# Opening reordered, five weight units split earlier, gelu results kept in PSUM

### What is the reference?

```python
x = x + xattn(layernorm(x), ctx)        # softmax(q k^T) v, ctx is 512 x 256 per entry
x = x + attn_block(layernorm(x))
x = x + ffn(layernorm(x))
# attn_block: Q, K, V = layernorms of three projections; phi = tanh(. @ Wf + bf) + 1
#             num = phiQ @ (phiK * score)^T V, den = phiQ @ sum(phiK * score)
#             a = layernorm(num / den) * ga + ba
#             out = a + (gelu(a @ W1 + b1) @ W2 + b2) + x          # W1 512 x 2048, W2 2048 x 512
# ffn:        sinkhorn gates (8 rounds), top-k tokens for each of 8 experts (512 x 512)
```

### What does the change do?

The constants are laid out anew and loaded in two parts. The first weight unit comes in two loads. The idle matmuls of the opening go from 18, 3, 8 to 16, 2, 7. The key-bias sums move behind the XK unit, tile by tile, and the softmax bias takes two VectorE operations in place of three a tile. Cross attention's splits of units 3, 5 and 6 take other places. The low halves of 6 and 17 to 21 go to GpSimd, those of 23, 26 and 29 to VectorE. Units 17 to 21 are split inside the attention, and TensorE makes the second tile's product by queries (`by_queries(1)`) ahead of the first early MLP product. Gelu writes to PSUM in place; the high half of its result is made by ScalarE, with up to one weight split between the two, and `split_behind` has one rule.

```diff
-POOL_UNITS = {1, 2, 3, 4, 5, 7, 8, 10, 12, 14, 15, 16} | {u for u in range(20, U_EXP) if u % 3 == 2}
+POOL_UNITS = {1, 2, 3, 4, 5, 6, 7, 8, 10, 12, 14, 15, 16, 17, 18, 19, 20, 21}
...
 def split_behind(u):
-    if u < 3:
-        return U_MLP + 4 + u
-    return splittable(U_W1[u]) if u >= 6 else U_MLP + 3 + 2 * u
+    return splittable(U_W1[u])
...
-            unit(0)
+            sp.dma_start(stage[:, 0, 0:UNIT // 2], d["weights"][0][:, 0:UNIT // 2]).then_inc(in_first, 16)
+            sp.dma_start(stage[:, 0, UNIT // 2:UNIT], d["weights"][0][:, UNIT // 2:UNIT]).then_inc(in_unit[0], 16)
...
             for u in range(4, 8):
                 unit(u)
-                if u == 6:
-                    row_part(0)
+            row_part(0)
+            sp.dma_start(cst[:, CONST_SPLIT:CONST_WIDTH], d["consts"][:, CONST_SPLIT:CONST_WIDTH]).then_inc(in_late, 16)
...
-            lows(4)
+            lows(3)
+            low_part(pool, 4, 0)
             rsqrt("x1", 0)
+            low_part(pool, 4, 1).then_inc(lo_pool, 1)
+            done[0] = 5
             lows(5)
-            low_part(pool, 7, 0)
+            low_part(pool, 6, 0)
             rsqrt("x1", 1)
-            low_part(pool, 7, 1).then_inc(lo_pool, 1)
-            done[0] = 8
+            low_part(pool, 6, 1).then_inc(lo_pool, 1)
+            done[0] = 7
+            lows(7)
             rsqrt("q", 0)
             rsqrt("k", 0)
             lows(8)
@@ -463,9 +466,11 @@
             rsqrt("v", 0)
             lows(15)
             rsqrt("v", 1)
-            lows(16)
-            for t in range(T):
-                rsqrt("o", t)
+            lows(17)
+            rsqrt("o", 0)
+            lows(19)
+            rsqrt("o", 1)
+            lows(21)
...
+            cross_probs(0)
             highs(3)
-            cross_probs(0)
             probs_copy(0)
...
-            highs(4)
+            highs(5)
             attended_copy(1)
             attended_high(1)
-            highs(5)
+            highs(6)
             norm_high("x1", 0)
...
-            highs(16)
+            highs(17)
             key_features(1)
-            highs(17)
+            highs(19)
             second_blocks(1)
+            highs(20)
             norm_high("o", 0)
+            highs(21)
...
-                if u >= 2:
-                    act.wait_ge(g_ready, u - 1)
+                h1 = bank(H1_BANKS[u % 4])
                 for o in range(2):
                     f = 2 * u + o
-                    ins = act.activation(g32[:, u % 2, o, :], bank(H1_BANKS[u % 4])[:, o * TOK:(o + 1) * TOK], ACT.Gelu,
-                                         bias=b1c[:, f:f + 1])
+                    part = h1[:, o * TOK:(o + 1) * TOK]
+                    ins = act.activation(part, part, ACT.Gelu, bias=b1c[:, f:f + 1])
                 ins.then_inc(g_raw, 1)
+                if u < MLP_UNITS - 1:
+                    highs(min(done[0], split_behind(u)))
+                act.wait_ge(g_raw, u + 1)
+                if u >= G_SLOTS:
+                    act.wait_ge(unit_mm, U_W2[u - G_SLOTS] + 1)
+                act.copy(gT[:, u % G_SLOTS, 0], split(h1, 2)).then_inc(g_high, 1)
...
-            dve.wait_ge(s0_mm, 1)
             for t in range(T):
-                dve.tensor_reduce(s0[:, t:t + 1], bank(S0_BANKS[t])[:, 0:2], AX, ALU.add).then_inc(s0_ready, 1)
-            dve.wait_ge(s0_ready, T)
-            for t in range(T):
-
+                s0 = bank(S0_BANKS[t])[:, 2:3]
+                dve.wait_ge(s0_mm, t + 1)
+                dve.tensor_reduce(s0, bank(S0_BANKS[t])[:, 0:2], AX, ALU.add).then_inc(s0_ready, 1)
                 dve.wait_ge(sc_mm, t + 1)
-                after(edge(dve.tensor_reduce(amax[:, t, 0:1], bank(6 + t), AX, ALU.max)))
-                after(edge(dve.tensor_tensor(amax[:, t, 1:2], amax[:, t, 0:1], s0[:, t:t + 1], ALU.add)))
-                dve.tensor_tensor(abias[:, t:t + 1], s0[:, t:t + 1], amax[:, t, 1:2], ALU.subtract)\
+                after(edge(dve.tensor_reduce(amax[:, t:t + 1], bank(6 + t), AX, ALU.max, negate=True)))
+                dve.wait_ge(s0_ready, t + 1)
+                dve.scalar_tensor_tensor(abias[:, t:t + 1], amax[:, t:t + 1], s0, s0, ALU.subtract, ALU.add)\
                     .then_inc(abias_ready, 1)
...
-                dve.wait_ge(g_raw, u + 1)
-                if u >= G_SLOTS:
-                    dve.wait_ge(unit_mm, U_W2[u - G_SLOTS] + 1)
-                after(edge(dve.tensor_copy(gT[:, u % G_SLOTS, 0], g32[:, u % 2])))
-                dve.tensor_tensor(gT[:, u % G_SLOTS, 1], g32[:, u % 2], gT[:, u % G_SLOTS, 0].bitcast(fp32), ALU.subtract)\
-                    .then_inc(g_ready, 1)
+                dve.wait_ge(g_high, u + 1)
+                dve.tensor_tensor(gT[:, u % G_SLOTS, 1], split(bank(H1_BANKS[u % 4]), 2),
+                                  gT[:, u % G_SLOTS, 0].bitcast(fp32), ALU.subtract).then_inc(g_ready, 1)
                 lows(split_behind(u))
...
-            keep_clock(18)
+            keep_clock(16)
             pe.wait_ge(in_ident, 16)
             x_transposes("x", 0, xn)
-            keep_clock(3)
+            keep_clock(2)
             x_transposes("x", 1, xn)
-            keep_clock(8)
+            keep_clock(7)
             for u in range(2):
                 stationary(U_XQ + u, [q_bank(2 * u + o) for o in range(2)], xT, both_ready("x") if u == 0 else lambda l, k: None,
                            BY_PART)
 
-            def by_key_bias(chunks):
-
-                for t in range(T):
-                    for k in chunks:
-                        for l in range(2):
-                            ins = pe.matmul(bank(S0_BANKS[t])[:, 0:2], qT[:, l, k, tile_cols(t)], bk_pair[:, k, :],
-                                            start=(k == 0 and l == 0), stop=(k == DC - 1 and l == 1))
-                return ins
-
+            def by_key_bias(t):
+
+                for k in range(DC):
+                    for l in range(2):
+                        ins = pe.matmul(bank(S0_BANKS[t])[:, 0:2], qT[:, l, k, tile_cols(t)], bk_pair[:, k, :],
+                                        start=(k == 0 and l == 0), stop=(k == DC - 1 and l == 1))
+                ins.then_inc(s0_mm, 1)
+
+            pe.wait_ge(qT_lo, 2)
+            stationary(U_XK, [banks[:, XK_BANKS][:, o, 0:TOK] for o in range(2)], qT, lambda l, k: pe.wait_ge((qT_hi, qT_lo)[l], k + 1), BY_INPUT)
             pe.wait_ge(vec_pairs, 1)
-            pe.wait_ge(qT_lo, 2)
-            by_key_bias(range(2))
-            stationary(U_XK, [banks[:, XK_BANKS][:, o, 0:TOK] for o in range(2)], qT, lambda l, k: pe.wait_ge((qT_hi, qT_lo)[l], k + 1), BY_INPUT)
-            by_key_bias(range(2, DC)).then_inc(s0_mm, 1)
+            by_key_bias(0)
             for n in range(CTXT_PARTS):
                 pe.wait_ge(in_ctxT[n], 16)
             pe.wait_ge(aT_ready, 1)
             for t in range(T):
+                if t == 1:
+                    by_key_bias(1)
...
+            by_queries(1)
             early_product(0, 0, whole_product)
-            by_queries(1)
...
-                        pe.wait_ge(g_raw, u - 3)
+                        pe.wait_ge(g_ready, u - 3)
```

More of the change, by code:

```diff
@@ L58 @@
 _at = 0
-for _name, _width in [("ident", P), ("block_mask", KVW), ("off_batch", TOK), ("head_of_row", H), ("row_to_feature", P),
-                      ("row_is_bc", BC * DC), ("same_batch", P), ("slot_code", P), ("token_id", 1), ("probe_mask", HC),
-                      ("ones", P), ("bias_sign", 1), ("bias_low", 1)]:
+for _name, _width in [("ident", P), ("block_mask", KVW), ("ones", P), ("bias_sign", 1), ("bias_low", 1),
+                      ("off_batch", TOK), ("head_of_row", H), ("row_to_feature", P), ("row_is_bc", BC * DC),
+                      ("same_batch", P), ("slot_code", P), ("token_id", 1), ("probe_mask", HC)]:
     CONST_COLS[_name] = (_at, _at + _width)
@@ L64 @@
 CONST_WIDTH = _at
+CONST_SPLIT = CONST_COLS["off_batch"][0]
 ROWS = ["gq", "gk", "gv", "betav", "ga", "ba"]
@@ L170, in build @@
         sv = place(T * DC * KVW).rearrange("p (t c w) -> p t c w", t=T, c=DC)
-        g32 = place(W).rearrange("p (s f q) -> p s f q", s=2, f=2)
         DENSE_PRODUCTS = DENSE * T
@@ L190, in build @@
         minus_half = sb("minus_half", [P, 1])
-        s0 = sb("s0", [P, T])
-        amax = sb("amax", [P, T, 2])
+        amax = sb("amax", [P, T])
         abias = sb("abias", [P, T])
@@ L274, in build @@
         in_rows = [sem(f"in_rows{n}") for n in range(ROW_PARTS)]
-        in_ident, in_const, in_cols, in_bias = (sem(n) for n in ("in_ident", "in_const", "in_cols", "in_bias"))
+        in_ident, in_const, in_late, in_cols, in_bias = (sem(n) for n in ("in_ident", "in_const", "in_late", "in_cols", "in_bias"))
+        in_first = sem("in_first")
         in_ctx, in_ctxT = [sem(f"in_ctx{t}") for t in range(T)], [sem(f"in_ctxT{n}") for n in range(CTXT_PARTS)]
@@ L307, in build @@
         early_mm, early_ready, early_T, h1_mm = sem("early_mm"), sem("early_ready"), sem("early_T"), sem("h1_mm")
```

(14 more changed lines are left out.)

### What does the profiler show before the change?

How to read it: one execution, slowest core, us unless ns; L and a number is a source line. 1 busy time by engine, 2 the same in 40 slices (tenths; PEclk the granted TensorE clock), 3 DMA queues, 4 the chain that set the end, 5 groups by cost and what they waited for, 6 DMA issues and landing times.

```text
span 189.3 us, 2750 instructions; the slowest of 8 cores (185.6 to 189.3 us)
## 1 busy us (share of the span) xinstructions
PE 170.6 (90%) x1022; PEld 133.8 (71%) x1022; DVE 118.8 (63%) x248; ACT 78.7 (42%) x142; POOL 55.7 (29%) x57
## 2 busy tenths in 40 slices
PE   7999979797999998986989997999249999999993
PEld 2589626485789976876969897888137888887641
DVE  1644064888896664775650999983495656557913
ACT  2263327361575905451125992570661513121220
POOL 1255050686265527730150083526001010000000
PEclk9999888999999999997999999999966999999999
DMA  4899999999956353630003263689999000000003
GB/s 127 247 235 338 380 313 302 254 360 261 284 199 206 87 206 111 213 123 0 0 2 114 83 211 89 216 259 320 326 347 338 35 0 0 0 0 3 0 0 111
DMA packets 9101, 31.72 MB, mean 168 GB/s; under 512 B 1144, under 2 KB 1528, under 8 KB 8832
## 3 DMA queue, kind: packets, MB, share of 16 engines
q1 hardware_dynamic: 9088, 31.55, 52.5%
HBM read 31.02 MB, written 0.52 MB: 167 GB/s over the span
## 4 chain that ended last, share of the span: by engine, by line
PE 64%; DVE 15%; DMA 7%; ACT 5%; issue 4%; SPq 3%; POOL 0%; DVEq 0%
PE banks L1146 26%; PE banks L1114 8%; DMA stage<-in_weights 7%; PE banks L1361 6%; DVE ring L352 5%; PE banks L1082 5%; PE banks L1086 3%; PE banks L1238 2%; DVE gT L982 2%; PE banks L1492 2%; SPq L407 2%; DVE gT L981 2%; ACT ring L490 2%; DVE bn_all L710 1%; PE banks L1225 1%
## 5 line engine op out<-in xcount | busy, mean ns | idle before, releaser
L358 POOL TENSOR_TENSOR ring<-stage,ring 128x512 fp32r<-128x512 f32 x32 | 44.5, 1416 | 53.7 <-ACT ring L490 53.7
L490 ACT CAST ring<-stage 128x1024 fp32r<-128x1024 f32 x35 | 36.1, 1057 | 4.5 <-DMA stage<-in_weights 4.5
L1146 PE MATMUL banks<-ring,xT 128*128 128x512 f32 x144 | 37.0, 399 | 0.0
L1146 PE MATMUL banks<-ring,gT 128*128 128x512 f32 x96 | 26.1, 425 | 6.1 <-DVE gT L982 6.1
L1146 PEld LDWEIGHTS banks<-ring,xT 128*128 128x128 f32 x144 | 26.2, 188 | 6.2 <-issue 1.2
L352 DVE TENSOR_TENSOR ring<-stage,ring 128x1024 fp32r<-128x1024 f32 x20 | 26.2, 1322 | 3.3 <-ACT ring L490 3.0
L1146 PEld LDWEIGHTS banks<-ring,gT 128*128 128x128 f32 x96 | 19.0, 206 | 10.5 <-DVE gT L982 6.5
L1114 PE MATMUL banks<-xT,ring 128*128 128x256 f32 x168 | 21.5, 284 | 1.0 <-DVE ring L352 1.0
L1114 PEld LDWEIGHTS banks<-xT,ring 128*128 128x128 f32 x168 | 21.0, 191 | 1.8 <-DVE ring L352 1.2
L497 ACT CAST xT<-banks 128x256 fp32r<-128x256 f32 x16 | 5.2, 376 | 17.0 <-PE banks L1086 17.0
L1361 PE MATMUL banks<-ring,xT 128*128 128x256 f32 x72 | 10.9, 310 | 1.1 <-ACT xT L497 1.1
(11 more groups left out here) (190 smaller groups left out, 238.6 us busy)
## 6 DMA issues: line engine op xcount, KB each, us to landing
stage<-in_weights SPq DMA_DIRECT2D x42, 512.0 KB, 10.5
area<-in_ctxT SPq DMA_DIRECT2D x4, 512.0 KB, 12.4
area<-in_ctx SPq DMA_DIRECT2D x2, 1024.0 KB, 17.5
rows<-in_weights SPq DMA_DIRECT2D x4, 512.0 KB, 9.6
rows<-in_rows SPq DMA_DIRECT2D x3, 512.0 KB, 23.4
res<-in_x SPq DMA_DIRECT2D x2, 256.0 KB, 3.3
cst<-in_consts SPq DMA_DIRECT2D x1, 469.5 KB, 17.3
out<-res SPq DMA_DIRECT2D x1, 256.0 KB, 2.2
```

Source lines behind the costliest of these rows:

```text
L358: return eng.tensor_tensor(half(u, 1)[:, f], stage[:, u % STAGES, f], half(u, 0)[:, f].bitcast(fp32), ALU.subtract)
L490: act.copy(half(u, 0), stage[:, u % STAGES, :]).then_inc(hi_split, 1)
L1146: ins = pe.matmul(out_, x(l, k), half(u, w)[:, k * D:(k + 1) * D], start=(first and k == 0 and n == 0), stop=(last and k == 1 and n == len ...
```

### How fast was the old version?

| | before |
| --- | --- |
| median of 3 runs | 189.22 us (189.19 to 190.69) |
| profiled execution, span | 189.3 us, core 2 (cores 185.6 to 189.3) |
| PE / DVE / ACT / POOL busy | 170.6 / 118.8 / 78.7 / 55.7 us |
| PE busy, 85 to 95 us; 135 to 145 us | 8.29 us; 5.07 us |
| DMA share, 85 to 95 us; 125 to 145 us | 0.01; 1.01 |
| granted PE clock, 85 to 95 us; 135 to 145 us | 0.83; 0.68 |

### What was expected?

The prediction took the load of weights, by way of ScalarE's order, as the bound where the change acts most. Its terms, 9.7 + 1.5 + 1.3 - 1.8 = 10.7 us, gave 178.5 us, range 175.5 to 182 us.

### Did it help?

The edit saved 5.4% of the run time.

The changed kernel takes 179.45 us (median of four runs), against 189.2 us before. In one of the four, 188.16 us, two cores had a granted clock of only 0.90; here and in the experiments, runs in which one die is over 1% longer than the other at a lower clock, or that lie over 1.5% above the fastest of their kernel, are left out of the comparisons. The other three runs read 178.75, 178.79 and 180.11 us, and the ratio is 0.9457 with a 95% interval of 0.9398 to 0.9517. That is about 10.3 us, clear of the noise. The profiled execution took 178.75 us and its slowest core (core 0) spans 177.0 us; the cores lie between 175.1 and 177.0 us, where before they lay between 185.6 and 189.3 us.

The account below looks back on a forecast made before the run.

Parts of the forecast that it names:

- The MLP's end: End of tile 0's MLP: PE stall of 6.11 us, slow matmuls 2.58 and earlier stall 1.02 all go, 9.7 us gained.
- Opening: Opening: key-bias sums (0.95 us) leave the path, partly returning between the scores, and the softmax bias shortens; 1.3 us gained.
- The product by queries: Attention's end: VectorE's 3.28 us wait for the second tile's product shrinks as it precedes an early MLP product; 1.5 us gained.
- The longer way to the first w2 unit: MLP's start: a 1.05 us split between first gelu and its high half delays the first w2 unit about 1 us.
- Denser GpSimd and ScalarE lists in the attention: Attention: denser GpSimd work and a longer ScalarE list cost some 0.8 us.
- The way to a slower kernel: Attention and MLP: added splits delay ScalarE and gelu high halves, 8 us; late loads stay; 191 us; slower by over 1%: 0.02.

### Why was the prediction right, and where it was off?

The prediction said 178.5 us in a range of 175.5 to 182 us; the time is 179.45 us. **The main cause of the gain is that splitting weight units 17 to 21 (making their high and low halves) during the attention frees staging slots there, so that the loads of units 25 to 29 start at 80.3 us and not at 98.7 us, the expert weights queued behind them land earlier, and ScalarE no longer sits in front of the last gelu waiting for a load.** Two runs show it. With the splits moved and the rest as before, the kernel took 180.1 us where the one before took 189.2 us. With the whole change, but six loads (and so those behind them in the queue) held back to about their old times, it took 186.0 us against 178.8 us, with a stall of PE among the last w2 units back on every core (2.8 to 7.1 us) and the slow matmuls behind it on the slowest one.

Point by point:

- **The MLP's end, 9.7 us (6.11 stall + 2.58 slow matmuls + 1.02 earlier stall).** The mechanism held in each part: all three are gone. The size was off. The 6.11 us were read on the slowest core, and the other seven cores stood for 3.19 to 4.26 us at the same place. On the slowest cores of the two profiled executions the MLP gave 10.2 us, in the median of the cores 8.2 us, and the second fits the time better: with 2.8 us ahead of the MLP and 0.7 us given back it makes 10.3 us. The clock's part was real: twelve matmuls that took 5.49 us behind the stall are part of thirty in 6.99 us now. The granted clock in the ten microseconds there was 0.68, a mix of TensorE's two levels (1.2 and 2.4 GHz): 0.50 from 140 to 144 us, when PE had just stood still for 6.11 us, and 1.00 again from 146 us. In the changed kernel it is 1.00, the upper level, in this stretch on all eight cores. The Trainium skill ("TensorE: Matmul & The Clock Gate", part 1) says that the throttled state is the default and that activity releases it; the trace agrees for this stall.
- **Opening, 1.3 us.** With the changed opening alone the kernel took 1.2 us less, and its MLP started 1.2 us earlier than that of a kernel that had only the gelu of the change, and so the old opening, at the same clock. The number held, in part by luck, as two steps behind it did not. The softmax bias was priced by an operation of 1.19 us, which took 0.16 us on six of the eight cores. And a term was left out: VectorE's split of unit 6, which took 2.19 us right in front of the add that starts the second tile's layernorm; with that split on GpSimd the add starts at 37.50 in place of 42.19 us, and the 1.12 us for which PE waited for this layernorm are gone. (Core 2 of the kernel before, on which this was read, had a clock of 0.81 from 18 to 32 us, so a part of the 4.69 us is the clock's: over all cores the add starts between 39.6 and 42.6 us in the kernel with the gelu alone, and between 36.3 and 38.8 us in that with the opening alone.) How much of the 1.2 us is due to that split was not run by itself.
- **The product by queries, 1.5 us.** With the product put back to its old place, the step from the first tile's transposes to the MLP takes 0.6 to 1.3 us more. The chain on VectorE did get 2.9 us shorter, but TensorE came to it only 2.0 us after its end: its own list had become the limit. The prediction counted 1.5 of the 3.28 us of VectorE's wait, and the run shows that this was a little too much.
- **The longer way to the first w2 unit, -1 us.** It was 0.69 us: from the first late w1 unit to the first w2 unit 2.87 us became 3.56 us on all kernels with the new gelu, and went back to 2.87 us without it.
- **Denser GpSimd and ScalarE lists in the attention, -0.8 us.** Not seen. With the splits moved alone, it took 62.62 us from the query projection to the MLP, and 62.95 us in the kernel with the gelu alone, whose attention is the old one. GpSimd was busy for 8.41 of the 10 us from 85 us on (1.21 us before), and ScalarE's splits found idle time. One of the five units, 17, had been split in the attention before as well, but its low half came at 97.46 us only, and so did its free slot.
- **The way to a slower kernel (splits in front of each gelu result, 8 us).** It didn't happen: PE works three w2 units behind, so only the first high half is on the path.

So the time of 179.45 us came out close to the forecast partly because errors of opposite sign met: the MLP and the product by queries gave less than predicted, and the losses were smaller too.

The parts do not add up: alone, the splits brought 9.0 us, gelu in PSUM 1.6 us and the opening 1.2 us, 11.8 us together without the 0.6 to 1.3 us of the product by queries, and the whole is 10.3 us. Gelu in PSUM is where they overlap. Alone it takes work off VectorE, staging slots come free sooner, and the stall falls from 4.07 to 2.84 us in the median; once the splits are early there is no stall left to shorten (28.20 us with the old gelu, 28.31 us with the new one, from the first w2 unit to the end of tile 0), and only its 0.69 us remain.

Gelu itself became a little shorter: 463 ns in the mean of 16 into PSUM (472 ns in the kernel with this part alone), against 479 to 482 ns into SBUF in four kernels. The Trainium skill ("ScalarE: Activation LUTs", on what each stage is for) calls PSUM the faster destination for ScalarE; the traces agree, by 7 to 19 ns.

One thing stays open: the kernel before and the changed one also differ in the clock of their profiled executions. The kernel before had 0.81 for some stretches on every core, the changed one on none, and how much of the 10.3 us that is was not measured. The kernel before took 189.2, 189.2 and 189.7 us in its three sets of runs, so it can hardly be much; and the kernel with the splits alone gained its 9.0 us over runs of the kernel before on its own chip.

### What carries over to other kernels?

When a stall late in a kernel is released by a DMA, look for the last stretch in which the DMA engines stood idle and ask which buffer was full there: the cure is work that frees that buffer, often an operation on another engine that could have run earlier. Read a stall, and the granted clock, on all cores and not on the slowest one alone, before adding a row to a sum. Two parts of a change that shorten the same wait are worth less together than apart, and each may bring a cost that stays once the wait is gone.

### What did the runs show of the hardware?

A stretch without a stall can be granted less than the full clock. Two kernels were run on another chip than the rest: the changed one with the product by queries back in its old place, and the changed one with gelu as before. In the second of them PE was busy without a break from 105 to 135 us, as in the changed kernel, yet the clock was lower. Windows of its core 1 (busy time and instructions of PE, PEld, DVE, ACT, POOL, then granted clock, DMA share, GB/s):

```profile
114.00:124.00 10.00, 10.00 (x56) 9.07 (x55) 7.08 (x9) 6.95 (x10) 0.00 (x0) 0.81 1.00 317
124.00:134.00 10.00, 10.00 (x55) 8.79 (x54) 5.68 (x7) 3.13 (x5) 0.00 (x0) 0.91 0.82 293
```

The granted clock of this core was 1.00 up to 108 us, 0.81 from 110 to 128 us and 1.00 from 130 us on, while PE stayed fully busy; all eight cores had 0.81 from 114 to 124 us. In this kernel, from the first w2 unit to the end of tile 0 took 30.09 us, against 28.20 us in the kernel with the splits alone, which has the same gelu, on the other chip. So a part of what a denser MLP gives is taken back there: about 1.9 us. 0.81 is neither of the clock's two levels.

The level comes and goes, and not always for a whole die. The kernel before shows it in its own profile. Here are the same six microseconds of its core 1 and, below, of its core 3, on the same die:

```profile
128.00:134.00 6.00, 5.11 (x21) 3.93 (x20) 1.80 (x3) 2.13 (x3) 1.26 (x1) 0.81 1.00 340
128.00:134.00 6.00, 5.96 (x34) 4.89 (x32) 2.78 (x2) 1.77 (x2) 2.82 (x2) 1.00 0.94 315
```

From 128 to 134 us cores 0, 1 and 4 to 7 had 0.81, and cores 2 and 3 had 1.00. From 20 to 30 us it was the other way round on that die: 0.81 on cores 2 and 3, 1.00 on cores 0 and 1. In the three profiles that show the level (the kernel before and the two on the other chip), the cores 0 and 1, 2 and 3, 4 and 5, 6 and 7 enter and leave it two by two, within half a microsecond or so. The changed kernel kept all eight cores busy without a break from 105 to 145 us at 1.00.

The Trainium skill ("TensorE: Matmul & The Clock Gate", part 1) tells of a peak-current limit that takes a die to 13/16 of the clock once three of its cores run dense matmuls. 13/16 is 0.8125, and the traces agree with this level; they differ on the rest, as two cores of a die can have it without the other two, and four busy cores a die can run without it. What sets it off stays open.
